# An attention loop in which sixteen of forty steps issue each maximum's product twice

## The chip, the cores and the metric

The kernel runs on one core of one Trainium2 chip. The metric is device time in microseconds (us) of one execution. In the profile PE is TensorE's matmuls, PEld its weight loads, DVE is VectorE, ACT ScalarE, POOL GpSimd, SP the queue that issues most transfers.

## The reference, cut to what matters

The input is 2 x 2048 tokens of 256 values. They are normalised, and from the result come an attention output `s` and the output `g` of a routed expert layer; the kernel returns `x + s * g`. The change touches only the attention:

```python
q, k = apply_rope(split(x @ Wq.T + bq)), apply_rope(split(x @ Wk.T + bk))
v = split(x @ Wv.T + bv)                       # 16 heads of 16 values
att = einsum('bhqd,bhkd->bhqk', q, k) / sqrt(16)
att = softmax(where(tril, att, -inf))          # causal, 2048 x 2048 per head
y = einsum('bhqk,bhkd->bhqd', att, v)
```

## The kernel before, in words

The program has four parts in a row: normalising and projecting (`normalise_route_project`), the experts (`run_experts`), the attention (`attend`) and a last part that projects and mixes (`finish`). Only `attend` is changed.

`attend` works through 8 groups (2 batches x 4 sets of four heads). A softmax over a row needs the row's maximum before the exponentials, and the kernel gets it by computing the scores twice, in two orientations:

- **A maximum** (`maximum`, L1434) is a product of 48 rows: 128 queries (weights, `qs`) against up to 512 keys (moving, `ks`), into one of three PSUM banks `p_m`. VectorE reads each bank and leaves one maximum per query: L1392 where all keys are allowed, L1389 with a mask added where the block touches the diagonal. The queue of PE may refill a bank only when the read three maxima earlier is done (`bank_free`, semaphore `max_read`); VectorE may read when the product has signalled `max_made`.
- **A score** (`score`, L1443) is the product in the other orientation, 50 rows (the two extra ones subtract the maxima), 128 keys against up to 512 queries, into `p_s`. ScalarE turns a pair of them into exponentials (L1355), GpSimd zeroes the part above the diagonal (L1307), and `values` (L1476) multiplies them with the values into `p_y`, two steps later.

A group has 40 steps, numbered here 0 to 39, four runs of 4, 8, 12 and 16 (`STEPS`; the runs are 512 queries each, a step is 128 keys). The last four steps of each run are diagonal (`diagonal`): 0 to 3, 8 to 11, 20 to 23 and 36 to 39. In them the scores are 512, 384, 256 and 128 columns wide, and so are the value products that follow two steps later, that is in steps 2 to 5, 10 to 13, 22 to 25 and, for the last four, 38, 39, 0 and 1 (the latter two of the next group). All other scores and value products are 512 wide.

The maxima run 22 steps ahead of the scores (`LAG`), in an order of their own (`MAXES`), so their width has nothing to do with whether the scores beside them are diagonal: the widths in the sixteen diagonal steps are 512, 512, 512, 512; 512, 256, 512, 512; 384, 512, 512, 128; 512, 512, 384, 512. In the last 22 steps of the last group no maxima are left.

Heads 0 and 2 of a group lie on the lower half of the array's rows, heads 1 and 3 on the upper one (`half`), so a product for a head of one half runs beside one for a head of the other. The order in a step is written out by hand in `pair`: for r = 0 and 1 it is maximum 2r, scores 2r + 1 and 2r, maximum 2r + 1; then comes `values` of two steps before. Called M0 to M3, S0 to S3 and V, a step on PE's queue reads M0, S1, S0, M1, M2, S3, S2, M3, V. At four places in a group (after the first maxima of a new run: steps 2, 18, 22 and 30) a small transposition follows (`turn`, L1462), which takes a bank of `p_m` too.

Of the kernel before, what the change touches and what calls it, by code (L numbers as in the profile page):

```python
# [14 lines left out]
P = 128  # L15
# [3 lines left out]
CH = 512  # L19
# [1030 lines left out]
def attend(nc, a, keep):  # L1050
# [8 lines left out]
    with ExitStack() as ctx:  # L1059
        def sb(name, shape, dt=F32):  # L1060
            return ctx.enter_context(nc.sbuf_tensor(name, shape, dt))
# [21 lines left out]
        qs = [q0, sb("qs1", [P, HP, T], F32R)]  # L1083
        ks = [k0, sb("ks1", [P, HP, T], F32R)]
# [58 lines left out]
        def half(h):  # L1143

            return h // 2, h % 2 * HALF

        def at_step(gs):

            return (gs // S, *STEPS[gs % S])

        def diagonal(gs):

            j, k = STEPS[gs % S]
            return k >= TC * j

        def cuts(gs):

            return gs // S * CUTS + sum(diagonal(s) for s in range(gs % S + 1))

        def turn_after(n):  # L1160

            return 0 < n <= ALL and (n - 1) % S in ENDS
# [251 lines left out]
        @block.tensor  # L1414
        def _(pe):
            t_ = nc.tensor
            unit = [0]

            def bank_free():

                if unit[0] >= MB:
                    pe.wait_ge(max_read, unit[0] - MB + 1)

            def maximum(n, h):

                j, t, c = MAXES[n % S]
                u = n // S % 2
                w = min(CH, (t + 1) * P - c * CH)
                bank_free()
                p, top = half(h)  # L1430
                rows = slice(top, top + KS)
                out = p_m[unit[0] % MB]
                unit[0] += 1
                t_.matmul(out[:, 0:w], qs[u][rows, p, t * P:(t + 1) * P], ks[u][rows, p, c * CH:c * CH + w]).then_inc(max_made, 1)  # L1434

            def score(gs, h):

                g, j, k = at_step(gs)
                skip = P * max(k - TC * j, 0)
                p, top = half(h)  # L1440
                rows = slice(top, top + KM)
                out = p_s[h // 2][:, h % 2]
                return t_.matmul(out[:, 0:CH - skip], ks[g % 2][rows, p, k * P:(k + 1) * P],  # L1443
                                 qs[g % 2][rows, p, j * CH + skip:(j + 1) * CH])

            def pair(gs, n, r):

                if n < ALL:
                    maximum(n, 2 * r)
                if gs:  # L1450
                    pe.wait_ge(p_ready, 2 * (gs - 1) + r + 1)
                score(gs, 2 * r + 1)
                score(gs, 2 * r).then_inc(s_made, 1)
                if n < ALL:
                    maximum(n, 2 * r + 1)

            def turn(n):

                j = MAXES[(n - 1) % S][0]
                bank_free()  # L1460
                pe.wait_ge(neg_ready, (n - 1) // S * CPB + j + 1)
                t_.transpose(p_m[unit[0] % MB][:, 0:P], neg_top[j % 2][:], ident_f[:]).then_inc(max_made, 1)  # L1462
                unit[0] += 1

            def values(gs):
                g, j, k = at_step(gs)
                skip = P * max(k - TC * j, 0)
                if diagonal(gs):
                    pe.wait_ge(p_cut, cuts(gs))
                else:  # L1470
                    pe.wait_ge(p_ready, 2 * gs + 2)
                if k == 0 and (g or j):

                    pe.wait_ge(y_ready, g * CPB + j)
                for h in range(HG):
                    mm = t_.matmul(p_y[h * R:(h + 1) * R, skip:CH], vs[g % 2][:, k, h * R:(h + 1) * R],  # L1476
                                   probs[gs % DEEP][:, h, 0:CH - skip], start=(k == 0), stop=(gs % S in ENDS))
                mm.then_inc(pv_done, 1)

            pe.wait_ge(c_loaded, 16 * 2)  # L1480
            pe.wait_ge(rows_set, 2)
            pe.wait_ge(in_loaded[0], 16 * PIECES)
            for n in range(LAG):
                for h in range(HG):
                    maximum(n, h)
                if turn_after(n):
                    turn(n)

            pe.wait_ge(rows_set, 4)
            for gs in range(ALL):  # L1490
                n = gs + LAG
                g, j, k = at_step(gs)
                if n < ALL and n % S == 0:

                    pe.wait_ge(in_loaded[n // S % 2], 16 * PIECES * (n // S // 2 + 1))
                if k == 0:

                    pe.wait_ge(top_stored[j], TOPS * (g + 1))
                for r in range(2):
                    pair(gs, n, r)  # L1500
                if gs % S == 2:
                    pe.wait_ge(v_loaded[g % 2], 16 * (g // 2 + 1))
                if gs >= 2:
                    values(gs - 2)
                if turn_after(n):
                    turn(n)
            values(ALL - 2)
            values(ALL - 1)
# [213 lines left out]
```

## Time and profile before

| | us |
|---|---|
| median of 3 runs | 1526.71 |
| lowest, highest run | 1516.42, 1536.99 |
| the profiled execution | 1535.05 |
| its span | 1533.3 |
| PE busy (share of the span) | 1361.9 (89%) |
| DVE busy | 1069.1 (70%) |
| ACT busy | 790.6 (52%) |

The profiled execution lies 8.3 us above the median of the runs, near the highest. The span is the time from the first to the last instruction of the core. PE is called busy while a matmul is in flight, also when it goes slowly, so its share does not say how near it is to its peak.
### The profile page before, as it was taken

What the parts mean: (1) busy time and instruction counts of PE and PEld (TensorE: products, weight loads), DVE (VectorE), ACT (ScalarE), POOL (GpSimd) and SP (SyncE); (2) the same over time, 40 slices, a digit from 0 to 9 for tenths busy, and PEclk for the clock granted to TensorE, in tenths of its full rate; (3) what the DMA queues carried; (4) which work ended last, traced back from release to release, by engine and by line L of the source; (5) the groups of instructions that cost most, each with busy time, mean ns of one, the idle gap of its engine ahead of it and who ended that gap; (6) DMA issues with size and microseconds to landing.
All of it is one profiled execution on the core that took longest, in us unless ns stands there. A gap on an engine that the chain in (4) does not pass through costs nothing. (4 is left out here: it accounts for less than half of the span.)

```text
span 1533.3 us, 23124 instructions
## 1 busy us (share of the span) xinstructions
PE 1361.9 (89%) x7826; PEld 784.4 (51%) x7826; DVE 1069.1 (70%) x2475; ACT 790.6 (52%) x1038; POOL 577.8 (38%) x611
## 2 busy tenths in 40 slices
PE   1868985999999969999999999899999999999855
PEld 1547774888888845434434343334434434443244
DVE  7478886444444359888887889787788888787043
ACT  1224553444444401675775676565665766667810
POOL 3734443222111021788787787771001010010123
PEclk9979997999999965898997999897887998799977
DMA  9689997343235222714615518327017026000166
GB/s 289 250 292 326 338 349 255 105 130 123 96 96 85 52 78 42 128 55 77 129 54 100 109 53 124 78 51 112 17 18 110 16 35 97 9 9 18 55 204 209
DMA packets 121745, 182.95 MB, mean 119 GB/s; under 512 B 12913, under 2 KB 78258, under 8 KB 118322
## 3 DMA queue, kind: packets, MB, share of 16 engines
q1 hardware_dynamic: 112434, 156.58, 39.4%
q0 software_dynamic: 9216, 25.18, 5.7%
q8 instruction: 50, 0.82, 0.2%
q14 instruction: 45, 0.37, 0.1%
HBM read 101.24 MB, written 75.76 MB: 115 GB/s over the span
## 5 line engine op out<-in xcount | busy, mean ns | idle before, releaser
L1355 ACT ACTIVATE probs<-p_s 128x1024 f32<-128x1024 f32 (+3 forms) x640 | 541.5, 895 | 340.1 <-PE p_s L1443 339.1
L1434 PE MATMUL p_m<-ks,qs 48*128 48x512 f32 (+3 forms) x1280 | 500.2, 475 | 44.7 <-DVE tops L1392 15.4
L1392 DVE TENSOR_REDUCE tops<-p_m 128x1 f32<-128x512 f32 x768 | 476.3, 683 | 87.2 <-PE p_m L1434 86.1
L1434 PEld LDWEIGHTS p_m<-ks,qs 48*128 48x128 f32 x1280 | 244.0, 208 | 401.3 <-DVE tops L1392 221.9
L1443 PE MATMUL p_s<-qs,ks 50*128 50x512 f32 (+3 forms) x1280 | 393.5, 436 | 3.2 <-ACT probs L1355 3.1
L1476 PE MATMUL p_y<-probs,vs 128*32 128x512 f32 (+3 forms) x2560 | 328.0, 588 | 5.3 <-POOL probs L1307 5.1
L1307 POOL TENSOR_SCALAR_AFFINE_SELECT probs<-probs 128x512 f32<-128x512 f32 x128 | 81.5, 637 | 488.5 <-ACT probs L1355 487.1
L1389 DVE CUSTOM_DVE_ANT_0 sifted<-p_m,after_row 128x384 f32<-128x384 f32 (+3 forms) x512 | 223.7, 486 | 28.9 <-PE p_m L1434 25.0
L1443 PEld LDWEIGHTS p_s<-qs,ks 50*128 50x128 f32 x1280 | 206.7, 203 | 31.9 <-ACT probs L1355 27.7
L944 DVE TENSOR_TENSOR hid_e<-p_eu,gelu_e 128x512 f32<-128x512 f32 x64 | 44.3, 692 | 119.5 <-ACT gelu_e L900 119.5
L511 POOL DMA_INDIRECT xb<-store,send x64 | 67.5, 1055 | 89.7 <-ACT q_high L541 64.8
L1476 PEld LDWEIGHTS p_y<-probs,vs 128*32 128x32 f32 x2560 | 52.5, 112 | 81.8 <-issue 64.1
L900 ACT ACTIVATE gelu_e<-p_eg 128x512 f32<-128x512 f32 x64 | 38.3, 598 | 97.1 <-PE p_eu L87 97.0
L87 PE MATMUL p_d<-w_h,hid_eh 128*128 128x256 f32 x256 | 72.6, 284 | 0.0
L1274 POOL DMA_INDIRECT got<-ob,fetch x64 | 65.8, 1029 | 17.2 <-issue 11.8
L87 PE MATMUL p_d<-w_h,hid_el 128*128 128x256 f32 x256 | 71.5, 279 | 0.0
L87 PE MATMUL p_d<-w_l,hid_eh 128*128 128x256 f32 x256 | 71.5, 279 | 0.0
L871 POOL TENSOR_TENSOR w_l<-w_first,w_h 128x2048 fp32r<-128x2048 f32 (+1 forms) x8 | 29.2, 3666 | 94.6 <-ACT w_h L916 82.9
L871 POOL TENSOR_TENSOR w_l<-w,w_h 128x2048 fp32r<-128x2048 f32 (+1 forms) x8 | 29.8, 3752 | 90.5 <-ACT w_h L916 83.1
L1290 POOL TENSOR_SCALAR part<-got,cw 128x256 f32<-128x256 f32 x64 | 58.7, 935 | 0.0
L948 DVE TENSOR_TENSOR hid_el<-hid_e,hid_eh 128x512 fp32r<-128x512 f32 x64 | 57.9, 904 | 0.7
L87 PE MATMUL p_eg<-xt_h,w_h 128*128 128x512 f32 x128 | 51.1, 399 | 0.0
(208 smaller groups left out, 1931.7 us busy)
## 6 DMA issues: line engine op xcount, KB each, us to landing
xb<-zeros SPq DMA_DIRECT2D x8, 1024.0 KB, 6.1
qkh<-q_high SPq DMA_DIRECT2D x32, 256.0 KB, 2.4
qkl<-q_low SPq DMA_DIRECT2D x32, 256.0 KB, 3.1
v<-v_out SPq DMA_DIRECT2D x8, 1024.0 KB, 6.5
rows<-xb SPq DMA_DIRECT2D x8, 1024.0 KB, 7.4
ob<-e_out SPq DMA_DIRECT2D x8, 1024.0 KB, 5.6
qs<-qkh SPq DMA_DIRECT2D x32, 256.0 KB, 7.8
ks<-qkh SPq DMA_DIRECT2D x32, 256.0 KB, 12.3
```

What stands on the lines that cost most here:

```text
L87: mm = pe.matmul(out, weights[a], moving[b], start=first and n == 0, stop=last and n == 2)
L511: nc.gpsimd.indirect_dma_start(a["xb"], bass.IndirectOffsetOnAxis(ap=send[:, k, t:t + 1], axis=0), xr_all[:, t, :], None).then_inc(sent, 16)
L871: nc.gpsimd.tensor_tensor(w_l[u][:, cols], w[u][:, cols], w_h[u][:, cols].bitcast(F32), ALU.subtract).then_inc(w_low, 1)
L1274: nc.gpsimd.indirect_dma_start(got[k][t % 2][:], None, a["ob"], bass.IndirectOffsetOnAxis(ap=keep["fetch"][:, k, t:t + 1], axis=0)).then_i ...
L1290: st.mark(g.tensor_scalar(part[k][:], got[k][t % 2][:], cw[:, 2 + k, t:t + 1], None, ALU.mult))
L1307: g.affine_select(own, own, [[0, HG], [1, P]], ALU.is_ge, zero, 0, -1).then_inc(p_cut, 1)
L1355: s_.activation(probs[gs % DEEP][:, 2 * r:2 * r + 2, 0:w], p_s[r][:, :, 0:w], ACT.Exp).then_inc(p_ready, 1)
L1389: v.tensor_tensor_reduce(sifted[unit % SIFT][:, 0:w], p_m[unit % MB][:, 0:w], after_row[:, CH - w:CH], 1.0, LOW, ALU.add, ALU.max, top).th ...
L1392: v.tensor_reduce(top, p_m[unit % MB][:, 0:w], AX.X, ALU.max).then_inc(max_read, 1)
L1434: t_.matmul(out[:, 0:w], qs[u][rows, p, t * P:(t + 1) * P], ks[u][rows, p, c * CH:c * CH + w]).then_inc(max_made, 1)
L1443: return t_.matmul(out[:, 0:CH - skip], ks[g % 2][rows, p, k * P:(k + 1) * P], qs[g % 2][rows, p, j * CH + skip:(j + 1) * CH])
L1476: mm = t_.matmul(p_y[h * R:(h + 1) * R, skip:CH], vs[g % 2][:, k, h * R:(h + 1) * R], probs[gs % DEEP][:, h, 0:CH - skip], start=(k == 0), ...
```

## The change

In a diagonal step each of the four maxima's products is issued twice. Both write the same columns of the same bank with the same operands; only the second signals `max_made`. The wait for the bank stands ahead of the first. No other engine gets another instruction. There are 120 diagonal steps with maxima left (16 in each of seven groups, 8 in the last), so 480 products and as many weight loads are added to the 1280 of before. Line numbers below L1433 move by two.

```diff
-            def maximum(n, h):
+            def maximum(n, h, twice=False):
...
                 out = p_m[unit[0] % MB]
                 unit[0] += 1
+                if twice:
+                    t_.matmul(out[:, 0:w], qs[u][rows, p, t * P:(t + 1) * P], ks[u][rows, p, c * CH:c * CH + w])
                 t_.matmul(out[:, 0:w], qs[u][rows, p, t * P:(t + 1) * P], ks[u][rows, p, c * CH:c * CH + w]).then_inc(max_made, 1)
...
                 if n < ALL:
-                    maximum(n, 2 * r)
+                    maximum(n, 2 * r, diagonal(gs))
...
                 if n < ALL:
-                    maximum(n, 2 * r + 1)
+                    maximum(n, 2 * r + 1, diagonal(gs))
```

PE's queue in step 10 of the first group (a diagonal one: scores 256 wide, maxima and value products 512), before. `p_m0` to `p_m2` are the three banks of the maxima, `p_s0` and `p_s1` the two pairs of scores, `p_y` the value products:

```order
1208 L1434 MATMUL p_m2<-ks0,qs0 128x512
1209 L1443 MATMUL p_s0<-qs0,ks0 128x256 x2
1210 L1434 MATMUL p_m0<-ks0,qs0 128x512
1211 L1434 MATMUL p_m1<-ks0,qs0 128x512
1212 L1443 MATMUL p_s1<-qs0,ks0 128x256 x2
1213 L1434 MATMUL p_m2<-ks0,qs0 128x512
1214 L1476 MATMUL p_y<-probs0,vs0 32x512 x4
```

The same step on PE's queue with the change:

```order
1232 L1435 MATMUL p_m2<-ks0,qs0 128x512
1233 L1436 MATMUL p_m2<-ks0,qs0 128x512
1234 L1445 MATMUL p_s0<-qs0,ks0 128x256 x2
1235 L1435 MATMUL p_m0<-ks0,qs0 128x512
1236 L1436 MATMUL p_m0<-ks0,qs0 128x512
1237 L1435 MATMUL p_m1<-ks0,qs0 128x512
1238 L1436 MATMUL p_m1<-ks0,qs0 128x512
1239 L1445 MATMUL p_s1<-qs0,ks0 128x256 x2
1240 L1435 MATMUL p_m2<-ks0,qs0 128x512
1241 L1436 MATMUL p_m2<-ks0,qs0 128x512
1242 L1478 MATMUL p_y<-probs0,vs0 32x512 x4
```

Each of the four products of a maximum stands behind a copy of itself; the copy of the first is ahead of the scores, the copy of the last ahead of the value products.

## Rows read from the trace of the kernel before

**Rows 1.** The page, 40 equal slices of the span: granted clock in tenths.
```profile
PEclk9979997999999965898997999897887998799977
```

**Rows 2.** Busy time by engine over the attention's loop: PE, PEld, DVE, ACT, POOL.
```profile
604.20:1452.40 848.20, 809.20 (x5063) 337.76 (x5062) 676.61 (x1754) 554.93 (x671) 375.43 (x476) 0.90 0.35 66
```

**Rows 3.** Timeline of PE, steps 10 to 14 of the third group, clock 1.00.
```profile
848.56 0.49 PE L1434 MATMUL p_m<-ks,qs 48*128 48x512 f32 x1
...
849.84 0.49 PE L1434 MATMUL p_m<-ks,qs 48*128 48x512 f32 x1 [0.31 <-DVE tops L1392]
850.26 1.07 PE L1476 MATMUL p_y<-probs,vs 128*32 128x512 f32 x8
851.25 0.49 PE L1434 MATMUL p_m<-ks,qs 48*128 48x512 f32 x1
...
852.95 0.85 PE L1476 MATMUL p_y<-probs,vs 128*32 128x384 f32 x8
853.73 0.49 PE L1434 MATMUL p_m<-ks,qs 48*128 48x512 f32 x1
...
855.43 0.64 PE L1476 MATMUL p_y<-probs,vs 128*32 128x256 f32 x8
856.00 0.44 PE L1434 MATMUL p_m<-ks,qs 48*128 48x384 f32 x1
...
857.64 0.43 PE L1476 MATMUL p_y<-probs,vs 128*32 128x128 f32 x8
...
858.00 0.50 PE L1443 MATMUL p_s<-qs,ks 50*128 50x512 f32 x1
858.34 0.39 PE L1434 MATMUL p_m<-ks,qs 48*128 48x512 f32 x1
```

**Rows 4.** Timeline of DVE in steps 10 and 11 of the same group.
```profile
849.09 2.48 DVE L1392 TENSOR_REDUCE tops<-p_m 128x1 f32<-128x512 f32 x4 [0.86 <-PE p_m L1434]
851.78 2.48 DVE L1392 TENSOR_REDUCE tops<-p_m 128x1 f32<-128x512 f32 x4 [0.21 <-PE p_m L1434]
```

**Rows 5.** Timeline of PE in step 2 of the fourth group, the last maximum.
```profile
930.44 0.49 PE L1434 MATMUL p_m<-ks,qs 48*128 48x512 f32 x1 [0.22 <-DVE tops L1392]
```

**Rows 6.** Timeline of PE at the lower clock, step 6 of the fifth group.
```profile
1050.33 0.79 PE L1434 MATMUL p_m<-ks,qs 48*128 48x512 f32 x1
1050.35 1.20 PE L1443 MATMUL p_s<-qs,ks 50*128 50x512 f32 x2
```

**Rows 7.** Busy time in steps 2 to 8 of each group, clock, DMA.
```profile
608.87:632.99 24.12, 24.03 (x116) 10.66 (x115) 17.53 (x39) 12.76 (x16) 17.85 (x22) 0.59 0.62 111
...
821.22:846.35 25.13, 24.72 (x119) 10.32 (x115) 17.37 (x39) 12.74 (x17) 17.47 (x22) 0.59 0.76 133
928.56:946.76 18.20, 17.31 (x118) 7.14 (x114) 17.17 (x39) 12.68 (x17) 17.15 (x22) 1.00 0.76 119
...
1151.84:1175.47 23.63, 23.23 (x119) 10.06 (x115) 17.37 (x39) 12.72 (x17) 1.90 (x3) 0.64 0.73 104
...
sum 181.80, PE 177.86 PEld 75.67 DVE 138.69 ACT 101.76 POOL 77.56; mean PE 22.23 PEld 9.46 DVE 17.34 ACT 12.72 POOL 9.70
```

**Rows 8.** The same for steps 22 to 29 of the third, fifth and seventh groups.
```profile
878.81:898.41 19.60, 18.62 (x135) 7.97 (x131) 17.47 (x52) 13.81 (x17) 18.68 (x24) 1.00 0.24 69
1093.85:1121.67 27.82, 25.69 (x135) 11.81 (x131) 19.19 (x53) 13.71 (x17) 1.54 (x3) 0.63 0.05 15
...
1313.73:1339.06 25.33, 24.62 (x135) 11.38 (x131) 17.75 (x52) 13.91 (x17) 1.55 (x3) 0.66 0.03 12
```

**Rows 9.** The same for a stretch ahead of a fall of the clock.
```profile
1095.00:1099.00 4.00, 2.12 (x14) 0.78 (x14) 3.90 (x8) 0.75 (x3) 0.63 (x1) 1.00 0.00 0
```

**Rows 10.** The same for steps 13 to 15 of the third and fourth groups.
```profile
856.00:863.44 7.44, 7.23 (x53) 3.09 (x49) 7.22 (x18) 6.63 (x8) 6.70 (x10) 1.00 0.34 118
956.43:971.14 14.71, 9.46 (x53) 4.30 (x49) 7.43 (x18) 6.77 (x8) 8.89 (x11) 0.65 0.69 153
```

**Rows 11.** Groups by line, engine and operation: the maxima's weight loads.
```profile
L1434 PEld LDWEIGHTS p_m<-ks,qs 48*128 48x128 f32 x1280 | 244.0, 208 | 401.3 <-DVE tops L1392 221.9 <-DVE tops L1389 102.4 <-issue 36.3
```

## The prediction

> **What bounds the kernel now.** I read the page's slices of the granted clock first. The attention's loop takes 848.2 us of the span [rows 2] and holds most of the slices in which the clock is under full [rows 1]. PE is busy for 809 us of it and DVE for 677, so neither share names the bound. The timeline does.
>
> At clock 1.00 take steps 10 to 14 [rows 3]. Each step begins with M0 (S1 beside it). The starts are 848.56, 851.25, 853.73, 856.00 and 858.00, so the steps last 2.69, 2.48, 2.27 and 2.00 us. Their maxima are 512 wide (the last 384), and DVE's work for the first two is the same. What differs is the width of V: 512, 384, 256 and 128, with 0.99, 0.78, 0.57 and 0.36 us from V's start to the next M0 (850.26 to 851.25, and so on). The step is V's time plus 1.70 us (1.64 with maxima of 384). So PE's time is on the path one for one. The 1.70 us is a loop through DVE: M0 starts at 848.56, DVE begins to read it at 849.09 [rows 4], M3 can't start until that read has given its bank back, M3 starts at 849.84 behind a wait for DVE, and V starts 1.70 us after M0. DVE waits in the same loop: 0.21 us in front of the next four reads [rows 4], "released by PE p_m". PE waits for DVE, DVE waits for PE, and V lies in the loop.
>
> The second thing is the clock. Steps 2 to 8 hold the same instructions in all eight groups. They take 18.20 us at clock 1.00 in the fourth group (and in the eighth, the same), 25.13 at 0.59 in the third, 23.63 at 0.64 in the sixth [rows 7]. The sum over the eight is 181.80; take off 2 x 18.20 and the first group's 24.12, and five groups share 121.28, which is 30.3 us more than 5 x 18.20. Steps 22 to 29 take 19.60 us at 1.00 and 27.82 and 25.33 in the two groups where the clock falls there [rows 8], 13.9 us more. Together seven falls cost 44.2 us. The first group begins at the lower clock already, brought along from the part before (5.9 us over 18.20), and in the fourth group steps 13 to 15 take 14.71 instead of 7.44 us behind a stall [rows 10]: 7.3 us.
>
> What did PE do before it fell? In one of these stretches it was busy 2.12 of 4.00 us at 1.00, with DVE busy 3.90 [rows 9]. The falls stand behind steps 0 to 2 and 21 to 23, where scores or value products are narrow and the maxima are wide, so that PE waits for DVE's reads. Those are diagonal steps, or next to them.
>
> **What the change does, part by part.**
>
> The price of a copy. Two products of 512 columns on the same half of the rows follow each other by 0.23 us at the full clock: the score that starts at 858.00 ends at 858.50, and the maximum behind it on that half, 858.34 + 0.39, ends at 858.73 [rows 3]. The second one's weights were loaded while the first ran. A copy is such a second product, so 0.23 us for 512 columns, in proportion for fewer.
>
> How many are on the path. In a doubled step the copy of M0 lets M0 signal 0.23 us later, and DVE, which is idle there, starts that much later. The copy of M3 stands between M3 and V, so V starts 0.23 us later. The copies of M1 and M2 are hidden: M3 waits for DVE's read of M0 anyway, and from the signalling product of M0 to M3 there are four places on PE (S0 beside M1, the copy of M1 beside M2, the copy of M2 beside S3, S2 beside M3), 4 x 0.23 = 0.92 us, against some 1.3 us that the way through DVE takes (M3 starts 1.28 us behind M0, 849.84 against 848.56 [rows 3]). If that cover were gone they would cost up to 0.1 us a step more. So 0.46 us per doubled step with maxima of 512. I see no term below that: the trace shows V's time going into the step undiminished at every width.
>
> Exceptions. In steps 2 and 3 the loop is broken by the transposition and by DVE being behind: in step 2 PE waits for DVE's reads, 0.22 us more ahead of the last maximum [rows 5]. Both copies fit in such waits. I count steps 2 and 3 at nothing; at full price they would be 0.9 us a group, 7 us in all.
>
> The sum at the full clock: the widths in the fourteen other diagonal steps add up to 6272 columns, 12.25 times 512. 12.25 x 0.46 = 5.6 us a group. Six groups (2nd to 7th): 33.8 us. In the eighth, steps 0, 1 and 8 to 11 have maxima left, 5.5 x 0.46 = 2.5 us. In the first, steps 0 to 3 run at the lower clock, where PE is the bound. There one product follows another on the same half by 0.43 us (1051.12 to 1051.55) [rows 6], and the queue of a step grows from four such places to seven: 3 x 0.43 = 1.3 us a step, 5.2 for four; the other diagonal steps of that group 5.6 - 0.9 = 4.7. Together 9.9 us. All groups: 46.2 us.
>
> Scores, ScalarE and GpSimd. The scores of heads 0 and 2 come 0.23 us later, but V uses them two steps on, and ACT is busy 555 of 848 us [rows 2]. Nothing.
>
> The clock. The copies go to just those steps in which PE has least to do, and they fill part of its waiting. I compare with steps that never fell by themselves: steps 12 and 13 have full scores, V of 256 and 128, maxima of 512 and 384 [rows 3], and stood at 1.00 in all seven groups without the stall. Step 1 with the change has eight products of 512, four of 384 and V of 128 in about 2.6 us, step 2 eight of 512, four of 256 and V of 512 in 3.6 us. That is as much as steps 12 and 13 or more. Steps 20 to 23 gain in the same way. So I expect the seven falls to go, 44.2 us. The bounds are nothing given back, and 44.2 plus the first group's 5.9. I take 44.2: the first group's low clock comes from before the loop. The stall of 7.3 us in the fourth group comes from a transfer that GpSimd waits for; nothing here moves it on purpose, and it may or may not come again. I keep half of it.
>
> The sum against the profiled execution: 1535.05 - 44.2 + 46.2 - 3.6 = 1533.5; I give 1534. The profiled execution of before is 8.3 us above its median. I read the 20 us between its runs as one to three falls more or fewer (5.4 to 8.2 us each); a kernel without falls has no such share, so the forecast is for its median too. It is 0.5% above 1526.71. About 2%, 30.5 us, is what a measurement of this kernel can tell from no change.
>
> One rule of the Trainium skill speaks against 0.23 us for a copy. In "TensorE: Matmul & The Clock Gate", part 3 (the mechanism), a weight load overlaps a running matmul only where the two use different row groups; a copy uses the same rows as its original, so its load would be exposed. The trace disagrees with that here: 0.23 us from end to end on one half [rows 3] leaves no room for a load of its own.
>
> **The rivals.**
>
> 1. The clock falls as before, only the price is paid. For it: nothing in the trace shows a doubled product, and copies that wait for nothing may be over before DVE is done, so PE idles all the same. Against it: steps 12 and 13. Price: 1535 + 46, and the doubled steps 2, 3 and 22, 23 now run at the lower clock, 1.3 us each, two for each of seven falls, 18 us: 1599 us, slower. It decides from about the fourth fall that stays: each is worth some 6.3 + 2.6 us, so with half of them the time is 1534 + 3.5 x 8.9 = 1565.
>
> 2. The copies are hidden. If DVE were the bound in the diagonal steps, a later signal would find it still busy. For it: DVE is busy 3.90 of 4.00 us in the thin stretch [rows 9], and steps 0, 1 and 39 are near it. Against it: DVE waits 0.21 us in a plain step [rows 4], and V's width passes undiminished. Only the first group's 5.2 us would be left: 1535 - 44.2 + 5.2 = 1496, faster by 2%.
>
> 3. The weight load of a copy is exposed. A load is recorded with 0.208 us in the mean [rows 11]. With two copies on the path in fourteen steps of seven groups and six of the eighth, 208 in all, that is up to 43 us: 1577. Against it are the 0.23 us above. This is what that rule of the Trainium skill would give here.
>
> **How the numbers follow.** The forecast has 0.67 (own range 1520 to 1550: steps 2 and 3 at full price, the stall, one fall left). Rival 1 in full 0.08, at about half 0.12. Rival 2 has 0.08, much of it as a half-hidden price near 1512. Rival 3 has 0.05. Faster by over 2% (under 1496): 0.04, half of rival 2. Slower (over 1557): 0.08 + 0.07 + 0.03 = 0.18. Within 2%: 0.78. The range leaves one in ten on either side: 1510 to 1572.
>
> **What would show it.** Right: PEclk 1.00 in steps 2 to 8 and 22 to 29 of all groups but the first, these stretches at 18.2 to 19 and 20 to 20.7 us; step 10 at 3.15 us instead of 2.69, step 11 at 2.94; V starting 0.23 us later behind M3, DVE's first read 0.23 us later behind M0's start; steps 12 to 19 unchanged. Wrong: clocks of 0.6 in those stretches (rival 1), step 10 still at 2.7 (rival 2), or step 10 over 3.4 with copies more than 0.3 us apart (rival 3).

## The result

| | before | with the change |
|---|---|---|
| median (12 runs each, us) | 1526.95 | 1544.52 |
| lowest, highest | 1515.13, 1540.61 | 1535.29, 1576.69 |
| profiled execution | 1535.05 | 1542.94 |
| attention's loop in it | 848.2 | 861.3 |

The ratio is 1.0137, with a 95% interval of 1.0093 to 1.0181: the change makes the kernel 1.4% slower. That is less than the 2% taken as the least difference to be told, but clear of this comparison's own interval. It compares the runs that are left when disturbed ones are set aside, so it is not the quotient of the two medians. The forecast was 1534, with a range of 1510 to 1572.

The page's slices of the granted clock answer to [rows 1]:

```profile
PEclk9679997999999955899899999999899999999978
```

From the 18th slice on there are nearly only nines. In the kernel before, most groups had a 7 or an 8.

The timeline of PE in step 10 of the third group, and the start of steps 11 and 12, answers to [rows 3]. L1435 is the copy, L1436 the product that signals, L1445 the scores, L1478 the value products:

```profile
852.36 0.49 PE L1435 MATMUL p_m<-ks,qs 48*128 48x512 f32 x1
...
852.69 0.52 PE L1436 MATMUL p_m<-ks,qs 48*128 48x512 f32 x2
...
853.86 0.49 PE L1435 MATMUL p_m<-ks,qs 48*128 48x512 f32 x1
854.20 0.39 PE L1436 MATMUL p_m<-ks,qs 48*128 48x512 f32 x1
854.52 1.07 PE L1478 MATMUL p_y<-probs,vs 128*32 128x512 f32 x8
855.52 0.50 PE L1435 MATMUL p_m<-ks,qs 48*128 48x512 f32 x1
...
858.48 0.49 PE L1436 MATMUL p_m<-ks,qs 48*128 48x512 f32 x1
```

The last copy ends at 854.35, its product at 854.59, 0.24 us apart. Step 10 lasts from 852.36 to 855.52, 3.16 us (2.69 before), step 11 until 858.48, 2.96 us (2.48 before). DVE begins to read M0 of this step 0.76 us after the step's start (0.53 before):

```profile
853.12 2.48 DVE L1392 TENSOR_REDUCE tops<-p_m 128x1 f32<-128x512 f32 x4 [1.20 <-PE p_m L1436]
```

Steps 2 to 8 of the second to seventh groups answer to [rows 7], busy time by engine, then clock and DMA:

```profile
719.64:738.68 19.04, 18.64 (x131) 8.58 (x127) 17.27 (x39) 12.63 (x16) 17.25 (x22) 1.00 0.73 115
...
941.77:962.32 20.55, 20.03 (x131) 9.21 (x127) 17.26 (x39) 12.63 (x16) 17.23 (x22) 0.92 0.72 112
...
sum 115.81, PE 113.29 PEld 52.09 DVE 103.57 ACT 75.79 POOL 57.77; mean PE 18.88 PEld 8.68 DVE 17.26 ACT 12.63 POOL 9.63
```

Five of these six stretches run at 1.00 (one of six before); the fourth group falls for a short time. Next the three stretches of [rows 8], then steps 13 to 15 of the second, third and fourth groups [rows 10]:

```profile
888.88:909.07 20.19, 19.50 (x142) 8.77 (x139) 17.27 (x52) 13.85 (x17) 18.99 (x25) 1.00 0.20 62
1103.19:1128.51 25.32, 23.98 (x143) 11.74 (x139) 19.00 (x53) 13.94 (x17) 1.31 (x3) 0.73 0.06 17
1321.12:1341.59 20.47, 19.76 (x142) 8.97 (x138) 17.37 (x52) 13.85 (x17) 1.31 (x3) 1.00 0.04 15
749.52:761.47 11.95, 10.36 (x54) 4.31 (x50) 7.62 (x18) 6.89 (x8) 9.90 (x12) 0.64 0.64 172
860.75:872.69 11.94, 9.75 (x54) 3.85 (x50) 7.61 (x18) 6.89 (x8) 9.29 (x11) 0.71 0.66 167
973.13:980.57 7.44, 7.22 (x54) 3.09 (x50) 7.22 (x18) 6.63 (x8) 6.58 (x8) 1.00 0.90 246
```

So the fall in steps 22 to 29 is gone in the seventh group and shorter in the fifth, and the stall, once in the fourth group, is now in the second and third (4.5 us more than 7.44 in each).

### The profile page after: what moved, and what is told of

Same layout as the page of the kernel before. It is cut to its first block and busy times, and to the rows that moved or that the text cites. A ratio compares the mean times of both kernels' runs of the same rounds, so it can differ in the third digit from the quotient of the medians.

```text
span 1541.2 us, 24084 instructions
## 1 busy us (share of the span) xinstructions
PE 1383.1 (90%) x8306; PEld 823.7 (53%) x8306; DVE 1070.2 (69%) x2475; ACT 792.0 (51%) x1038; POOL 579.3 (38%) x611
## 5 line engine op out<-in xcount | busy, mean ns | idle before, releaser
L1436 PE MATMUL p_m<-ks,qs 48*128 48x512 f32 (+3 forms) x1280 | 462.3, 428 | 25.4 <-DMA after_row<-in_after_row 9.0
L1445 PE MATMUL p_s<-qs,ks 50*128 50x512 f32 (+3 forms) x1280 | 390.1, 414 | 3.3 <-ACT probs L1355 3.0
L1436 PEld LDWEIGHTS p_m<-ks,qs 48*128 48x128 f32 x1280 | 238.8, 199 | 236.2 <-DVE tops L1392 135.1
L1478 PE MATMUL p_y<-probs,vs 128*32 128x512 f32 (+3 forms) x2560 | 311.0, 559 | 3.7 <-POOL probs L1307 3.7
L1445 PEld LDWEIGHTS p_s<-qs,ks 50*128 50x128 f32 x1280 | 208.0, 192 | 40.6 <-ACT probs L1355 30.8
L1435 PE MATMUL p_m<-ks,qs 48*128 48x512 f32 (+1 forms) x480 | 185.4, 444 | 6.2 <-DVE tops L1392 1.8
L1435 PEld LDWEIGHTS p_m<-ks,qs 48*128 48x128 f32 x480 | 83.6, 190 | 123.2 <-DVE tops L1392 61.3
L1478 PEld LDWEIGHTS p_y<-probs,vs 128*32 128x32 f32 x2560 | 51.1, 109 | 87.2 <-issue 63.5
```

## The experiments

Each kernel was profiled once and timed beside the kernel before on the same chip. Times of steps are from that one profile; how often the clock fell in it is one draw of something that varies between executions, so it is read together with the times. Every run also has a mean granted clock of its own: 0.874 to 0.913 in the 43 runs of the kernel before that accompany the experiments, 0.912 to 0.935 in the twelve with the change. Step times at clock 1.00 agree within 0.03 us between all kernels, in the second to seventh groups, wherever the code is the same.

**Which copies are on the path.** e1 doubles M1 and M2 alone, e2 M0 and M3 alone.

```diff
-                    maximum(n, 2 * r, diagonal(gs))
+                    maximum(n, 2 * r, diagonal(gs) and r == 1)
...
-                    maximum(n, 2 * r + 1, diagonal(gs))
+                    maximum(n, 2 * r + 1, diagonal(gs) and r == 0)
```

> Copies of M1 and M2 alone, in all diagonal steps (240 copies instead of 480). Theory A (only the copies of M0 and M3 lie in the loop through DVE; those of M1 and M2 fit beside DVE's read of M0): at full clock step 10 stays at 2.70 us, step 11 at 2.49, the group at 100.4 us. If half the copies also keep the clock up, the time is some 1490 to 1510 us, at least 10 below the kernel before. Rival B (each copy costs a quarter of the 0.46 us wherever it stands): step 10 at 2.93, a group at 103.4 us, time near the kernel before. Rival C (half the copies are too little for the clock): full-clock steps as in A, but falls in steps 2 to 8 as before the change, time as before, 1527.

Median 1519.8 us against 1535.2, ratio 0.9965 (0.9907 to 1.0023). PE's timeline of step 10 of its third group:

```profile
844.10 0.50 PE L1436 MATMUL p_m<-ks,qs 48*128 48x512 f32 x1
...
845.38 0.49 PE L1436 MATMUL p_m<-ks,qs 48*128 48x512 f32 x1
845.80 1.06 PE L1478 MATMUL p_y<-probs,vs 128*32 128x512 f32 x8
846.80 0.49 PE L1436 MATMUL p_m<-ks,qs 48*128 48x512 f32 x1
```

The step is 2.70 us, M3 starts 1.28 us behind M0, as before. Half of the copies cost nothing; rival B is out. The clock still fell behind step 2 in three of the second to seventh groups, so of rival C about half is true. The 1490 to 1510 us of theory A did not come: besides these falls, steps 13 to 15 stalled in the second and third groups (13.75 and 14.17 us instead of 7.44).

The reverse, r == 0 and r == 1 exchanged:

> Copies of M0 and M3 alone, in all diagonal steps (240 copies). Theory A: the whole price stays, step 10 at 3.16 us at full clock, a group at 106.4; with half the copies and longer steps the clock falls about as often as in the kernel before: 1545 to 1585 us. Rival B: step 10 at 2.93, group 103.4.

Median 1557.96, ratio 1.0155 (0.9996 to 1.0314). PE in step 10 of the third group, with the start of step 11:

```profile
847.32 0.50 PE L1435 MATMUL p_m<-ks,qs 48*128 48x512 f32 x1
...
850.49 0.49 PE L1435 MATMUL p_m<-ks,qs 48*128 48x512 f32 x1
```

Step 10 takes 3.17 us, and all diagonal steps are within 0.02 us of the change's: the other half pays the whole price. The clock fell in steps 2 to 8 of two groups.

**Place.** e3 moves the copies to sixteen steps with full scores:

```diff
+            ELSEWHERE = (*range(14, 20), *range(26, 36))
...
-                    maximum(n, 2 * r, diagonal(gs))
+                    maximum(n, 2 * r, gs % S in ELSEWHERE)
...
-                    maximum(n, 2 * r + 1, diagonal(gs))
+                    maximum(n, 2 * r + 1, gs % S in ELSEWHERE)
```

> All four maxima doubled, but in steps 14 to 19 and 26 to 35 instead of the diagonal ones (as many copies, 6784 instead of 7296 columns). If the copies give back time by filling the thin steps, that is lost here: the clock falls behind steps 0 to 2 as before and the price of some 40 us is paid: 1560 to 1590 us, above the change by 15 to 40. Rival (the copies cost little, or the clock is held by more work anywhere): as the change, within 10 us.

Median 1570.48, ratio 1.0273 (1.0176 to 1.0371). Four of the six stretches of steps 2 to 8 ran below 1.00 again, the third group's furthest:

```profile
826.57:853.05 26.48, 26.14 (x119) 10.88 (x115) 17.68 (x39) 12.79 (x17) 18.24 (x24) 0.54 0.81 134
```

The price is about that of the change (3.17 us in step 14, 2.74 before; 106.45 us for a group at full clock), and little comes back: five falls are left of the seven, and the mean clock of the four runs, 0.897 to 0.914, is that of the kernel before. The place is worth the difference of the ratios, 1.0273 against 1.0137, some 21 us, with intervals that just touch.

**Columns or instructions.** e4 leaves all 480 copies where they are and makes each 16 columns wide:

```diff
-                    t_.matmul(out[:, 0:w], qs[u][rows, p, t * P:(t + 1) * P], ks[u][rows, p, c * CH:c * CH + w])
+                    t_.matmul(out[:, 0:16], qs[u][rows, p, t * P:(t + 1) * P], ks[u][rows, p, c * CH:c * CH + 16])
```

> All four copies in the diagonal steps, each 16 columns wide instead of up to 512: as many instructions and weight loads, 3% of the columns. If the price is columns at 0.23 us per 512, step 10 stays within 0.1 us of 2.70; if it is the instruction and its weight load, step 10 takes 2.9 to 3.16 us. If the clock follows the columns in the thin steps, it falls as before the change (steps 2 to 8 at 0.6 in most groups), time 1527 to 1545 us; if the mere number of products held it, the falls go and the time is near 1500.

Median 1587.05, ratio 1.0344 (1.0191 to 1.0497), the slowest of all. Step 10 of the third group:

```profile
866.95 0.27 PE L1435 MATMUL p_m<-ks,qs 48*128 48x16 f32 x1
...
868.34 0.27 PE L1435 MATMUL p_m<-ks,qs 48*128 48x16 f32 x1 [0.20 <-DVE tops L1392]
868.48 0.48 PE L1436 MATMUL p_m<-ks,qs 48*128 48x512 f32 x1
...
869.88 0.27 PE L1435 MATMUL p_m<-ks,qs 48*128 48x16 f32 x1
```

It lasts 2.93 us, 0.24 more than before: a copy of 3% of the columns costs half the price, 0.12 us. The clock fell behind step 2 in four of six groups, and in two of them it stayed down through the doubled steps 8 to 11 and beyond. In its four runs the mean clock was 0.836 to 0.885, mostly under the 0.874 to 0.913 of the kernel before, against an expected time of 1527 to 1545 us; why it is lower than without copies is open. So wide copies in these steps hold the clock up and the number of products does not; and the copy has a floor that is not its columns.

**The stall.** e5 takes e1 and adds copies of S3 and S2, in the gap in which PE waits before M3:

```diff
-                score(gs, 2 * r + 1)
-                score(gs, 2 * r).then_inc(s_made, 1)
+                for h in (2 * r + 1, 2 * r):
+                    if diagonal(gs) and r == 1:
+                        score(gs, h)
+                    last = score(gs, h)
+                last.then_inc(s_made, 1)
```

> As e1 (copies of M1 and M2 in the diagonal steps), and there S3 and S2 twice too, where PE waits for DVE before M3 anyway. Theory A (what fills PE's waits is free, and what fills them keeps the clock up): at full clock the group stays within 0.5 us of 100.4, the clock falls in fewer groups than with e1 (where it fell in four behind step 2), time 1500 to 1515 us, ratio to the kernel before 0.985 to 0.995. Rival (score copies delay M3): step 8 and 20 over 2.85 us, group 102 or more, time no better than e1.

Median 1512.63 against 1529.88, but the ratio is 0.9984 (0.9957 to 1.001), so no difference to be told. Its ten runs lie between 1510.4 and 1517.6 us, the nineteen of the kernel before beside it between 1509.4 and 1553.7. The steps say more. All six stretches of steps 2 to 8 are at 1.00 and last 18.2 us, and a group without other trouble takes 100.5 us (100.4 before at 1.00): the copies are free and the clock holds. But steps 13 to 15 stalled in three groups. The second group, with the waits around the stall:

```profile
741.84:757.64 15.80, 10.49 (x54) 4.34 (x50) 7.62 (x18) 6.90 (x8) 10.03 (x13) 0.63 0.63 148
```

```profile
POOL mix L1284 <- DMA x_in<-in_x: 6.1, 1, 6.1
PE p_y L1481 <- POOL probs L1307: 5.2, 1, 5.2
```

The chain reads from top to bottom: GpSimd waits for a transfer of x, its cut of step 11 stands behind that wait in its queue, and PE's value products need the cut.

When x arrives depends on the clock of the same group. Here are the issues of x and of two of the last transfers of the next group's heads (`ks`), and the time from the issue of x to its landing, for the third group of the kernel before (clock fallen behind step 2, no stall) and for its fourth (no fall, stall):

```profile
835.22 0.58 POOL L1278 DMA_DIRECT2D x_in<-in_x  x1
837.08 0.90 SPq L1018 DMA_DIRECT2D ks<-qkl  x2
x_in<-in_x POOLq DMA_DIRECT2D x1, 128.0 KB, 8.9
...
940.48 0.91 SPq L1018 DMA_DIRECT2D ks<-qkl  x2
942.54 0.59 POOL L1278 DMA_DIRECT2D x_in<-in_x  x1
x_in<-in_x POOLq DMA_DIRECT2D x1, 128.0 KB, 18.7
```

GpSimd asks for x 18.5 us after the group's start in both. The heads' last transfers are issued behind the store of a finished output, which the fall delays: 20.3 us after the start of the third group, behind x, and 16.4 us after that of the fourth, ahead of x. So x lands some 27 us after the group's start where the clock fell, and some 37 us where it held, while step 10, behind whose cut GpSimd wants it, starts sooner (24.9 us instead of 31.8). In the second to fourth groups of the kernel before, the change, e1, e2 and e5, x landed at 27 to 31 us in the four groups with a fall, none of which stalled, and at 34.3 to 38.0 us in the eleven without one, ten of which did (in e2's second group x came at 34.3 us, early enough). That the transfers share the DMA engines is my explanation of the later landing; it is read from the rows, and no run moves the transfers themselves.

e6 to e8 start GpSimd's mixing two steps later, so that its wait is behind the cut: in the change, in e5 and in the kernel before.

```diff
-                t, turn = divmod(gs, MIX_STEPS)
-                if t < NT:
+                t, turn = divmod(gs - 2, MIX_STEPS)
+                if 0 <= t < NT:
```

> The change as it is, with GpSimd's mixing work two steps later, so that its wait for the transfer of x no longer stands ahead of the cut of step 11. Theory: the stalls in step 13 (two groups in the profile, 9.4 us with the low clock behind them) are this wait; they go, and the time is 5 to 10 us below the change, 1535 to 1540 us. Rival (the stall comes from the transfers that ACT or PE wait for): steps 13 still take 4 to 7 us in one or more groups, time as the change.

Median 1539.64, ratio 1.0151 (1.0043 to 1.0259) where the change had 1.0137. Steps 13 take 2.00 us in all groups, so the stall is that wait. Its time didn't show in the total: the clock fell behind step 2 in two groups, for 5.9 and 7.0 us. PE's queue is the change's own, and the mean clock of its four runs, 0.926 to 0.931, is too, so the two profiles together say that with all four copies the clock fell in three of twelve such stretches, against ten of twelve in the kernel before and e8. Whether the difference between one and two is chance isn't settled.

> e5 and the later mixing together: 1490 to 1508 us, ratio to the kernel before 0.978 to 0.99, no stall in step 13. If the two effects don't add up (another wait takes the place), within 3 us of e5.

Median 1482.41 (1481.71 to 1488.77) against 1529.88, ratio 0.9767 (0.9667 to 0.9867). It is faster; the interval doesn't settle whether by 2%. That is 8 us below the range expected. All engines' busy time and the clock in steps 2 to 8 of the second group, steps 22 to 29 of the fifth, and the loop as a whole:

```profile
710.08:728.28 18.20, 17.89 (x130) 8.35 (x127) 17.17 (x39) 12.90 (x17) 16.82 (x22) 1.00 0.81 126
...
1062.36:1087.88 25.52, 23.82 (x141) 11.75 (x138) 19.27 (x53) 13.99 (x17) 1.59 (x3) 0.73 0.06 17
...
602.56:1403.17 800.61, 783.72 (x5559) 364.21 (x5558) 675.71 (x1754) 558.36 (x671) 375.55 (x476) 0.98 0.37 70
```

The loop is 800.6 us where it was 848.2 [rows 2], at a mean clock of 0.98 instead of 0.90. DVE and ACT do what they did, PE does more. Some of it is luck of this execution: in the first group the clock came back sooner (the group took 103.1 us, 109.2 in e5 and 109.3 in e9).

> The kernel before with the later mixing alone, no copies: tells the stall's part from the copies'. The stall in step 13 goes (7.3 us in the profiled execution, at most one or two groups), the falls behind step 2 stay: 1518 to 1528 us, ratio 0.993 to 1.0.

Median 1522.63, ratio 0.9953 (0.9886 to 1.0019): alone the later mixing is worth little. No stall, and five of six groups fell behind step 2.

**The last fall.** In e7 one fall was left, in the fifth group. DVE's timeline there:

```profile
1062.84 1.74 DVE L1412 RECIPROCAL inverse<-sums 128x256 f32<-128x256 f32 x1
```

PE waits 1.46 us for the read behind it. It is the same place as in [rows 9], where PE waited 1.81 us. e9 moves the reciprocal:

```diff
-                    if n == (NG * S + LAG + ENDS[2] - 2, ALL)[b]:
+                    if n == (NG * S + LAG + ENDS[2] + 4, ALL)[b]:
```

> e7 with VectorE's reciprocal of the sums (1.74 us, in step 21 of the fifth group, PE waits 1.46 us for it and the clock falls) six maxima later, beside full steps. Theory: the last fall goes, steps 22 to 29 of the fifth group take 19.7 to 21.5 us instead of 25.5, time 1475 to 1481 us, 3 to 5 below e7. Rival (a wait of that length makes the clock fall wherever it stands): the fall comes some steps later, time as e7, 1482.

Median 1481.61, ratio 0.9734 (0.9692 to 0.9776), all of it below 0.98. Steps 22 to 29 of the fifth group:

```profile
1066.11:1088.61 22.50, 20.97 (x142) 9.36 (x138) 19.55 (x55) 13.98 (x17) 1.61 (x3) 0.89 0.06 19
```

They take 22.50 us instead of 25.52: the fall came in step 28, right behind the reciprocal's new place, where scores and value products are full. The rival is right about that, and the total does not differ from e7's.

**Are both kinds of copies needed?** e10 is e7 without the copies of scores, e11 e7 without those of maxima.

> e7 without the score copies (copies of M1 and M2 and the later mixing): if the score copies are what holds the clock in steps 2 to 8, it falls there again in about half the groups, 1492 to 1508 us; if the copies of M1 and M2 do it alone, within 4 us of e7.

Median 1510.32, ratio 0.9912 (0.9847 to 0.9977); the clock fell in steps 2 to 8 of four of six groups.

> e7 without the copies of maxima (S3 and S2 twice in diagonal steps and the later mixing): narrow copies, 384, 256 and 128 columns in steps 1 to 3. The clock falls behind step 2 in two or more groups, 1490 to 1510 us. Rival (any product in that gap does): within 4 us of e7.

Median 1516.54, ratio 0.9968 (0.9905 to 1.0031), five of six groups. Neither kind does it alone; together they did in all six groups, in e5, e7 and e9.

## Why the prediction came out as it did

The time lay in the range, and "within 2%" was the likeliest class. The steps one by one:

**The price of a copy** held: 0.46 us forecast for a doubled step of 512, 0.47 measured in steps 8, 10, 11, 21, 36 and 37, half of it for 256 columns (step 9: 2.45 against 2.22). Step 1, also of 512, took only 0.35 us more; why is open.

**Which copies are on the path** held, and e1 and e2 show it: M1 and M2 free, M0 and M3 all of it.

**Steps 2 and 3 at nothing** was right for step 2 (3.56 before and after) and wrong for step 3, which takes 2.95 instead of 2.56 us. The transposition does not break the loop there, it only delays DVE's first read a little, so the copy of M0 is covered for 0.07 us and the rest is paid. A group at full clock takes 106.4 instead of 100.4 us, 5.95 for the 5.6 forecast.

**The first group** was put at 9.9 us and took 8.3 (114.9 against 106.6). The last group took 3.9 for 2.5, 0.4 of it step 3 and some of it a short fall. All groups: 6 x 5.95 + 8.3 + 3.9 = 47.9 us for the 46.2 forecast.

**The clock** was to give back 44.2 us and gave back 37. Of the five falls behind step 2 none is left but a short one of 1.5 us, in another group. The one in the fifth group's step 22 stayed (25.32 us, some 5.1 over the 20.2 of the other groups). The failed step is the reading of that stretch: I took [rows 9] for a thin step like the others, but DVE's 3.90 busy us held the end of a reciprocal (1.74 us, from 1094.33 to 1096.07 in the trace of before) that comes once, and the reads queued behind it (2.42 us for the four from 1095.99 on), and a copy on PE does not shorten these. PE still waited 1.17 us there (1.81 before).

**The stall** is the step that failed in its mechanism. I wrote that nothing in the change moves it on purpose and kept half of one. It did grow, from 7.3 us to 9.0 (11.95 and 11.94 against 7.44), because the change removed the falls that had kept it away: without a fall PE wants the cut sooner, and x is issued behind the heads' transfers instead of ahead of them and lands some 9 us later. So part of the clock's gain was given back there.

In the profiled executions the loop grew by 47.9 - 37.2 + about 1.7 = 12.4 us by these terms, and by 13.1 from its first score to its last value product ([rows 2] and 861.3 us). The rest of the program was 5.2 us shorter in that execution, as the part ahead of the loop varies by several us. So the three misses (1.7 us of price, 7.0 of clock, 5.3 of stall) all lie on the slow side and add up to 14 us; that the profiled execution came out at 1542.9 and not nearer 1548 is luck, of a part that the change doesn't touch.

**The rivals.** Rival 1 (the clock is not held) is out in this form, but e3 and e4 show what a copy costs where it does not hold the clock, 1570 and 1587 us; it was put at 1599. Rival 2 (hidden copies) is false for M0 and M3 and true for M1 and M2, which the prediction had said, without drawing what follows: a kernel with only the free copies. Rival 3 (weight load exposed) is false for wide copies.

It has a true core in narrow ones, though. The rule of the Trainium skill in "TensorE: Matmul & The Clock Gate", part 3, keeps weight loads on the same rows from overlapping; the copies of 512 columns follow at 0.23 to 0.24 us, and the trace disagrees. The Trainium skill, in part 2 of "TensorE: Matmul & The Clock Gate" under "LDWEIGHTS (loading the stationary operand)", has the load's time go by its columns, which gives an estimate of 128 / 1.2 = some 107 ns here. Each load is recorded with 0.18 to 0.19 us, but the loads of M3's copy and of its product start 0.11 us apart (853.86 and 853.97), and a copy of 16 columns cost 0.12 us, near the estimate. My reading, which no run tries apart, is that what follows on the same rows comes after its own load or after the columns of the one before, whichever takes longer.

## What to carry to other kernels

In these runs filler on TensorE paid only where the engine waits anyway. Find the wait (here between S2 and M3), put as many columns there as fit, and leave alone whatever another engine waits for; two of the four copies cost 6 us a group, the other two nothing. Before counting on a faster stretch, look for transfers whose place in the order of issue its slowness had set: here x came 9 to 10 us later once the clock held. The best versions here, e7 and e9, combine small edits, none of which showed 1% by itself: free copies of two maxima and two scores, and a wait moved behind the work that others need.

## What the runs showed of the hardware

Products of 48 rows and few columns have a floor of about 0.12 us on their half of the array: 16 and 128 columns cost a doubled step the same 0.22 to 0.24 us for two copies (e4 in step 10, e3 in step 32, 2.19 against 1.97), 256 columns 0.23, 512 columns 0.47.

A single wait of PE of 1.06 to 1.8 us for the reads behind the reciprocal was followed by a fall of the clock to 1.2 GHz in twelve of thirteen profiles: 1.46 us in e7, 1.06 us in e9, there beside full steps too. The wait's length alone doesn't decide it. The change and e6 have the same queue on PE, and these are their waits, the change's followed by a fall (0.73 in its steps 22 to 29) and e6's by none, with e6's steps 22 to 29 in the last row:

```profile
1105.78 0.50 PE L1435 MATMUL p_m<-ks,qs 48*128 48x512 f32 x1 [1.17 <-DVE tops L1392]
...
1104.57 0.49 PE L1435 MATMUL p_m<-ks,qs 48*128 48x512 f32 x1 [1.16 <-DVE tops L1392]
...
1101.97:1123.24 21.27, 19.45 (x142) 8.79 (x138) 18.78 (x53) 13.86 (x17) 1.32 (x3) 1.00 0.07 20
```

In e4's second group the clock was low from step 2 into step 21, and the group took 128.2 us where its steps at full clock add up to 103.5.
